# A graph attention layer and a routed expert layer in fp32: expert weights split early, and a new order of a graph's work on four engines

## The chip, the cores and the metric

One core of one Trainium2 chip runs the kernel. The metric is the time of one execution on the device in microseconds (us). A core has five engines that take their instructions in program order, each from its own queue: TensorE (PE, and PEld for its weight loads), VectorE (DVE), ScalarE (ACT), GpSimd (POOL) and SyncE (SP, which here only issues DMAs). They meet through semaphores.

## The reference

Sixteen graphs of 512 nodes with 256 features pass a graph attention layer; all 8192 tokens then pass a mixture of eight experts, each token through the best two.

```python
x = x + gnn(layernorm(x), W, a, beta, adj)
x = x + ffn(layernorm(x), Wg, bg, W1, b1, W2, b2)

# gnn
h = x @ W;  s1, s2 = h @ a1, h @ a2
e = leaky_relu(s1[:, :, None] + s2[:, None, :], 0.2) * mask
out = elu(softmax(e, axis=2) @ h + beta * h)
# ffn: 8 experts, top 2
topk_vals, topk_idx = top_k(x @ Wg + bg, 2)
w = softmax(topk_vals)
h = x @ W1[e] + b1[e];  a, g = split(h)
out = sum over the two experts of w * ((silu(a) * g) @ W2[e] + b2[e])
```

## The kernel before

The program has two stages. The **graph stage** treats one graph after the other in a software pipeline written out by hand: `graph_steps` calls a function `step(G)` on each engine, and in step i, `G[0]` is graph i, `G[1]` graph i-1, down to `G[4]`, graph i-4. The first six steps (0 to 5) and the last ones are written out, and the eight or ten between are a loop of two steps (`Fori`). In one step:

- `G[0]`: the graph's rows are transposed on PE (`transpose_x`), copied by ACT (`xT`), multiplied with the weights in four tiles of 128 nodes (`project`), and scaled by ACT into `hs`; `spread_s2` puts s2 into a PSUM bank. The next graph's layer norm starts on DVE (`moments1`), its root on POOL (`rstd1`).
- `G[1]`: for each of four tiles ACT forms the scores (`plus_s1`, tile `at_s`), DVE the leaky ReLU (`leaky`) and mask and row maximum (`scores`, tile `em`), ACT the exponential (`probs`, tile `pb`). PE transposes it (`transpose_p`), ACT copies it (`pT`), PE multiplies it with `hs` (`attend`, bank 7), and DVE scales the result into `zb` (`attended`). The buffers `at_s`, `em`, `pb` and `pT` are double; bank 7 is single, so each `attend` waits for the `attended` before it. POOL prepares `zb` (line 489). These tiles reach over into the next step (`G[2]`).
- `G[2]`, `G[3]`: ELU and residual (`xr`, `ez`, `x1`), second layer norm (`moments2`, `shift2`, `normalise_x1`), transposes for the gate.
- `G[4]`: gate logits, the two best experts, the rank of each token in its expert's list (`ranks`, `ranked`, `slots`). POOL then scatters the rows with eight indirect DMAs (line 528) into `expert_rows`.

The expert weights are also split in this stage, one of 16 units per step: SP loads a unit into `wst1` and `wst2` once the unit before is done (`wlo_done`), ACT writes the high fp16 half (`whi`, lines 843 and 844), POOL scales the staging tile in place (lines 505 and 506) and subtracts the high half (lines 514 and 515) into `w1l` and `w2l`.

The **expert stage** follows when the last graph's rows are scattered. SP reads tiles of 256 rows (line 418), PE multiplies them with three products of halves, and POOL adds results to the output. It takes the weights from the four arrays w1h, w1l, w2h, w2l, which it reads only now.

In the order of each engine a step is a loop over `t` in 0 to 3, with conditions that say which piece stands in which quarter.

Of the kernel before, what the change touches and what calls it, by code (L numbers as in the profile page):

```python
# [29 lines left out]
P = 128  # L30
# [15 lines left out]
def build_gat_moe(nc, x, adj, gW, ga, gbeta, Wg, bg, W1, b1, W2, b2, out):  # L46
# [146 lines left out]
    with ExitStack() as ctx:  # L193
# [15 lines left out]
        w_in = sem("w_in")  # L209
# [64 lines left out]
        wsc_done = sem("wsc_done")  # L274
# [24 lines left out]
        REST = 3 + NI  # L299
# [37 lines left out]

        def late(G):

            return not G[1]  # L340
# [3 lines left out]
        def _(sp):  # L344
# [4 lines left out]
            def more_constants():  # L349

                for i in range(2):
                    sp.dma_start(adj_nat[i], adj_v[:, 2 * i:2 * i + 2, :]).then_inc(adj_in, 16)
                sp.dma_start(wg[:, :, :], Wg.rearrange("(k p) e -> p k e", p=P)).then_inc(rest_in, 16)
# [3 lines left out]
                sp.dma_start(b2b[:, :, :], b2.rearrange("e c -> (e c)").partition_broadcast(P)).then_inc(rest_in, 16)  # L357
# [7 lines left out]
            def step(G):  # L365
                if G[0]:
                    q, s = G[0]
                    b = 2 * q + s
                    if not isinstance(b, int) or b + 1 < B:
# [6 lines left out]
                    wait(sp, wlo_done, 2 * b)  # L376
                    sp.dma_start(wst1[:, :], W1_v[b]).then_inc(w_in, 16)
                    sp.dma_start(wst2[:, :, :], W2_v[b]).then_inc(w_in, 16)
                    if isinstance(b, int) and b == 0:
                        more_constants()  # L380
                    if isinstance(b, int) and b == 1:
                        padding()
# [53 lines left out]
        def _(pool):  # L436
# [43 lines left out]
            def step(G):  # L480
                if G[1]:
                    q, s = G[1]
                    b = 2 * q + s

                    pool.wait_ge(h_sb, NI * b + NI)
                    wait(pool, rl_done, b - 1)
                    wait(pool, ez_done, b - 1)
                    pool.nop(nofuse=True)
                    pool.tensor_scalar(zb[s][:, :, :], hs[s][:, :, 2:C + 2], betat[:, 0:1], -1.0, ALU.mult, ALU.add).then_inc(bh_done, 1)
                if G[3]:  # L490
                    q, s = G[3]
                    b = 2 * q + s
                    pool.wait_ge(ln2_mv, NI * b + NI)
                    pool.nop(nofuse=True)
                    pool.tensor_scalar(ve2[:, :], mv2[:, :, 1], EPS, 1.0 / (SX * SX), ALU.add, ALU.mult).then_inc(ve2_done, 1)
                    pool.wait_ge(ve2_done, b + 1)
                    wait(pool, xn2_done, NI * b)
                    pool.tensor_tensor(rs2[:, :], ve2[:, :], halfs[:, :], ALU.pow).then_inc(rs2_done, 1)
                if G[0]:
                    q, s = G[0]  # L500
                    b = 2 * q + s

                    pool.wait_ge(whi_done, 2 * b + 2)
                    pool.nop(nofuse=True)
                    pool.tensor_scalar(wst1[:, :], wst1[:, :], SW, 1.0, ALU.mult, ALU.mult).then_inc(wsc_done, 1)
                    pool.tensor_scalar(wst2[:, :, :], wst2[:, :, :], SW, 1.0, ALU.mult, ALU.mult).then_inc(wsc_done, 1)
                if next_graph(G) and not G[4] and G[1]:
                    rstd1(*next_graph(G))
                if G[0]:
                    q, s = G[0]  # L510
                    b = 2 * q + s
                    pool.wait_ge(wsc_done, 2 * b + 2)
                    pool.nop(nofuse=True)
                    pool.tensor_tensor(w1l[:, b, :], wst1[:, :], w1h[:, b, :], ALU.subtract).then_inc(wlo_done, 1)
                    pool.tensor_tensor(w2l[:, bass.ds(b * KC, KC), :], wst2[:, :, :], w2h[:, bass.ds(b * KC, KC), :], ALU.subtract).then_inc(wlo_done, 1)
                if next_graph(G) and G[4]:
                    rstd1(*next_graph(G))
                if G[4]:
                    q, s = G[4]
                    b = 2 * q + s  # L520

                    pool.wait_ge(slot_done, b + 1)
                    pool.wait_ge(xn2_done, NI * b + NI)
                    pool.wait_ge(ed_done, b + 1)
                    pool.nop(nofuse=True)
                    for k in range(2):
                        for n in range(NI):
                            pool.indirect_dma_start(  # L528
                                out=rows_d, out_offset=bass.IndirectOffsetOnAxis(ap=slot[s][:, k * NI + n:k * NI + n + 1], axis=0),
                                in_=xn2[s][:, n, :], in_offset=None).then_inc(scattered[s], 16)  # L530
# [26 lines left out]
        def _(pe):  # L557
            def step(G):
                for t in range(NI):
                    if t == 2 and G[4] and not late(G):  # L560
                        ranks(G[4], rank_ps[0])
                    if m := tile_at(G, t, 3):
                        attend(*m)
                    if m := tile_at(G, t, 2):
                        transpose_p(*m)
                    if t == 1 and G[4] and late(G):
                        ranks(G[4], rank_ps[1])
                    if t == 0 and G[4]:
                        gate(G[4])
                    if t == 1 and G[0]:  # L570
                        transpose_x(G[0])
                    if t == 2 and G[0]:
                        project(G[0], 0)
                    if t == 3 and G[0]:
                        project(G[0], 2)
                    if t == 3 and G[3]:
                        transpose_x1(G[3])
                    if t == 3 and G[0]:
                        spread_s2(G[0])
# [12 lines left out]
            def project(front, n0):  # L592
# [5 lines left out]
                for n in range(n0, n0 + 2):  # L598

                    wait(pe, h_sb, NI * b + n - 1)  # L600
                    if n == 0:

                        wait(pe, lg_done, b - 3)
                    for k in range(KC):
                        i_ = pe.matmul(bank[3 + n % 2][:, 0:C + 2], xT[:, k, n * P:(n + 1) * P], wxc[:, k, :],  # L605
                                       start=(k == 0), stop=(k == KC - 1))
                    i_.then_inc(h_ps, 1)
# [135 lines left out]

            pe.wait_ge(table, 3)
# [27 lines left out]
        def _(sc):  # L772
# [4 lines left out]
            def step(G):  # L777
                for t in range(NI):
                    if m := tile_at(G, t, 1):
                        probs(*m)  # L780
                    if t < NI - 1 and G[1]:
                        plus_s1(G[1], t + 1)
                    if m := tile_at(G, t, 2):
                        probs_t(*m)
                    if t == 1 and G[4]:
                        q, s = G[4]
                        sc.wait_ge(d_done, 2 * q + s + 1)
                        act_(meta(xn2[s], ED), meta(xn2[s], ED), ACT.Exp).then_inc(ed_done, 1)
                    if t == (1 if G[4] else 2) and G[0]:
                        whi(2 * G[0][0] + G[0][1])  # L790
                    if t == 1 and G[0]:
                        q, s = G[0]
                        b = 2 * q + s
                        for k in range(KC):
                            sc.wait_ge(t1_done, KC * b + k + 1)

                            wait(sc, h_ps, NI * b)
                            act_(xT[:, k, :], bank[k][:, :], ACT.Copy).then_inc(xT_sb, 1)
                    if t == 3 and G[2]:
                        q, s = G[2]  # L800
# [468 lines left out]
```

## Time and profile before

| | |
|---|---|
| median of 3 runs | 1016.83 us (1016.28 to 1018.95) |
| the profiled execution | 1017.02 us |
| its span, first to last instruction | 1015.3 us |
| graph stage, to the first load of expert rows | 403.29 us |
| expert stage | 612.01 us |

The span is 1.7 us shorter than the profiled execution's own time. Busy time of an engine is a union of its instructions; on PE the end of an instruction is modelled, and it overlaps the next one.

### The profile page before, as it was taken

To read this page: it belongs to the slowest core of one execution; us is meant where nothing else is said; L and a number is where in the kernel's file an instruction comes from. 1 tells how busy PE (TensorE), PEld (TensorE's weight loads), DVE (VectorE), ACT (ScalarE), POOL (GpSimd) and SP (SyncE) were. 2 spreads that over 40 slices of the span, in tenths; PEclk is the share of its full clock that TensorE was granted. 3 is DMA by queue.
4 is the path that set the end of the run, shared out by engine and by line. 5 is a ranking of instruction groups with operands and counts; after the bars stand their busy time and mean duration, and the time that the engine had idled before them with its cause. 6 is when DMAs were issued, how large, how long until landed. Compare 5 with 4: busy or idle time off the path is not lost. (4 is left out here: it accounts for less than half of the span.)

```text
span 1015.3 us, 28687 instructions
## 1 busy us (share of the span) xinstructions
PE 905.9 (89%) x7082; PEld 800.5 (79%) x7083; DVE 728.1 (72%) x2381; ACT 507.2 (50%) x1092; POOL 520.8 (51%) x437
## 2 busy tenths in 40 slices
PE   4778889998898852899999999999999999999994
PEld 3667777777777752799999999999999999999994
DVE  4677888898888853477777777677777676777773
ACT  3566667777667641344444444444444444444441
POOL 5466888888888675033333333333333333333333
PEclk9898988899888975899999999999999999999997
DMA  5513544345543245043443433333344333334333
GB/s 199 167 66 126 186 165 146 135 143 177 184 166 120 84 148 188 23 64 64 65 65 63 63 66 63 62 62 62 62 65 69 64 62 62 62 63 66 63 62 37
DMA packets 53902, 98.01 MB, mean 97 GB/s; under 512 B 7984, under 2 KB 30832, under 8 KB 53744
## 3 DMA queue, kind: packets, MB, share of 16 engines
q0 software_dynamic: 26592, 35.67, 20.6%
q1 hardware_dynamic: 26864, 61.74, 19.1%
q10 hardware_dynamic: 416, 0.26, 0.1%
q8 instruction: 12, 0.20, 0.1%
q14 instruction: 18, 0.15, 0.0%
HBM read 50.94 MB, written 46.70 MB: 96 GB/s over the span
## 5 line engine op out<-in xcount | busy, mean ns | idle before, releaser
L542 POOL DMA_INDIRECT out_dram<-ys,tok x142 | 221.3, 1559 | 389.5 <-DVE ys L1226 348.5
L723 PE MATMUL bank<-xsT,w1h 128*128 128x256 f16 x2272 | 342.6, 274 | 3.3 <-DVE xsT L1177 3.3
L893 ACT ACTIVATE sil<-bank,b1T 128x256 f32<-128x256 f32 x284 | 133.9, 471 | 311.0 <-PE bank L723 294.0
L723 PEld LDWEIGHTS bank<-xsT,w1h 128*128 x2272 | 222.9, 98 | 30.4 <-issue 3.9
L1186 DVE SCALAR_TENSOR_TENSOR act<-bank,b1S,sil 128x256 f32<-128x256 f32 x284 | 134.3, 483 | 119.0 <-ACT sil L893 56.7
L723 PE MATMUL bank<-xsT,w1l 128*128 128x256 f16 x1136 | 217.6, 273 | 0.0
L637 PE MATMUL bank<-hs,pT 128*128 128x257 f32 x512 | 145.1, 433 | 35.0 <-DVE zb L1045 33.6
L528 POOL DMA_INDIRECT expert_rows<-xn,slot x128 | 139.0, 1086 | 44.9 <-issue 38.9
L736 PE MATMUL bank<-w2l,ah 128*128 x568 | 154.8, 273 | 0.0
L736 PE MATMUL bank<-w2h,ah 128*128 x568 | 154.8, 273 | 0.0
L736 PE MATMUL bank<-w2h,al 128*128 x568 | 154.8, 273 | 0.0
L637 PEld LDWEIGHTS bank<-hs,pT 128*128 128x128 f32 x512 | 105.2, 214 | 53.7 <-issue 35.6
L723 PEld LDWEIGHTS bank<-xsT,w1l 128*128 x1136 | 111.5, 98 | 13.2
L907 ACT ACTIVATE ah<-act 128x256 f16<-128x256 f32 x284 | 109.8, 413 | 20.1 <-DVE act L1186 18.5
L1213 DVE SCALAR_TENSOR_TENSOR al<-act,ah 128x256 f16<-128x256 f32 x284 | 112.5, 416 | 5.8 <-ACT ah L907 5.7
L1021 DVE SCALAR_TENSOR_TENSOR at_s<-at_s 128x512 f32<-128x512 f32 x64 | 69.3, 1082 | 37.0 <-ACT at_s L853 37.0
L867 ACT ACTIVATE pT<-bank 128x512 f32<-128x512 f32 x64 | 38.1, 595 | 70.2 <-PE bank L625 70.2
L605 PE MATMUL bank<-wxc,xT 128*128 128x258 f32 x256 | 64.5, 396 | 5.5 <-ACT hs L817 3.5
L860 ACT ACTIVATE pb<-em,nmax 128x512 f32<-128x512 f32 x64 | 46.4, 725 | 31.6 <-DVE nmax L1052 31.6
L736 PEld LDWEIGHTS bank<-w2l,ah 128*128 128x128 f16 x568 | 55.6, 98 | 6.4
L736 PEld LDWEIGHTS bank<-w2h,al 128*128 128x128 f16 x568 | 55.6, 98 | 6.4
L736 PEld LDWEIGHTS bank<-w2h,ah 128*128 128x128 f16 x568 | 55.6, 98 | 5.7
(130 smaller groups left out, 1276.7 us busy)
## 6 DMA issues: line engine op xcount, KB each, us to landing
xs<-expert_rows SPq DMA_DIRECT2D x71, 260.0 KB
xt<-in_x_dram SPq DMA_DIRECT2D x16, 512.0 KB, 4.7
wst<-in_L_ffn_W_dram SPq DMA_DIRECT2D x16, 512.0 KB
xr<-in_x_dram SPq DMA_DIRECT2D x16, 512.0 KB, 3.3
out_dram<-xr SPq DMA_DIRECT2D x16, 512.0 KB, 4.6
wst<-in_L_ffn_W_dram SPq DMA_DIRECT2D x16, 256.0 KB
expert_rows<-pad SPq DMA_DIRECT2D x9, 260.0 KB, 3.2
out_dram<-ys,tok POOLq DMA_INDIRECT x142, 3.8
```

The costliest lines, as they stand in the source:

```text
L528: pool.indirect_dma_start(out=rows_d, out_offset=bass.IndirectOffsetOnAxis(ap=slot[s][:, k * NI + n:k * NI + n + 1], axis=0), in_=xn2[s][: ...
L542: pool.indirect_dma_start(out=acc_d, out_offset=bass.IndirectOffsetOnAxis(ap=tok[s][:, j:j + 1], axis=0), in_=ys[s][:, j, :], in_offset=No ...
L605: i_ = pe.matmul(bank[3 + n % 2][:, 0:C + 2], xT[:, k, n * P:(n + 1) * P], wxc[:, k, :], start=(k == 0), stop=(k == KC - 1))
L637: i_ = pe.matmul(bank[7][:, 0:C + 1], pT[i % 2][:, j, :], hs[s][:, j, 2:C + 3], start=(j == 0), stop=(j == NI - 1))
L723: i_ = pe.matmul(o, w[:, e * KC + k, f:f + P], xsT[s][:, h * KC + k, :], start=(n_ == 0), stop=(n_ == 3 * KC - 1))
L736: i_ = pe.matmul(bank[6 + s][:, j * C:(j + 1) * C], a[s][:, k, j * P:(j + 1) * P], w[:, e * KF + k, :], start=(n_ == 0), stop=(n_ == 3 * K ...
L860: act_(pb[i % 2][:, :], em[i % 2][:, :], ACT.Exp, bias=nmax[:, i % 2, :]).then_inc(p_done, 1)
L893: act_(sil[m % 2][:, :], bank[2 + m][:, 0:T], ACT.Silu, bias=b1T[:, bass.ds(e * MT + m, 1)], scale=1.0 / (SX * SW)).then_inc(sil_done, 1)
L907: act_(ah[s][:, m, :], act[m % 2][:, :], ACT.Copy, scale=SA / (SX * SW)).then_inc(ah_done, 1)
L1021: ve.scalar_tensor_tensor(at_s[i % 2][:, :], at_s[i % 2][:, :], ALPHA, at_s[i % 2][:, :], ALU.mult, ALU.max).then_inc(lr_done, 1)
L1186: ve.scalar_tensor_tensor(act[m % 2][:, :], bank[2 + m][:, T:2 * T], b1S[:, bass.ds(e * MT + FA + m, 1)], sil[m % 2][:, :], ALU.add, ALU.m ...
L1213: ve.scalar_tensor_tensor(al[s][:, m, :], act[m % 2][:, :], SA / (SX * SW), ah[s][:, m, :], ALU.mult, ALU.subtract).then_inc(al_done, 1)
```

## The change

The graph stage is written anew in two respects; what is computed stays, and the expert stage's order is the same.

First, the weights. `SPLIT` puts 4, 3, 3, 3, 2 and 1 units in steps 0 to 5, and none later. A unit is staged where no half is written yet: the last four units' places in `w1h`/`w2h` and `w1l`/`w2l` serve as four staging slots (`SLOT` 0 to 3), the old staging tiles as a fifth, for the last two units. ACT writes the high half as before. The low half is now one DVE instruction for each of the two arrays (`weights_low`, a multiply and a subtract together); POOL does nothing for the weights. SP issues five units' loads at the start, behind and around the adjacency matrix, and others in groups ahead of the next graph's rows. The b2 broadcast moves from step 0 to step 5.

Second, the order. The loop over `t` is replaced by a written list on PE, ACT, DVE and POOL. The one-graph pieces are the same; `project` and the `hs` copies are now four pieces of one tile each and no longer two pairs.

```diff
+        SPLIT = (0, 4, 7, 10, 13, 15, 16)
+        SLOT = (0, 1, 2, 3, 0, 1, 2, 3, 0, 1, 2, 3, 1, 3, 4, 4)
+        def staged(u):
+            if SLOT[u] == 4:
+                return wst1[:, :], wst2[:, :, :]
+            w1, w2 = ((w1h, w2h), (w1l, w2l))[SLOT[u] // 2]
+            c = NCH - 4 + 2 * (SLOT[u] % 2)
+            return (w1[:, c:c + 2, :].bitcast(F32).rearrange("p a f -> p (a f)"),
+                    w2[:, c * KC:(c + 2) * KC, :].bitcast(F32).rearrange("p (k a) f -> p k (a f)", k=KC))
...
+            def load_weights(u):
+                v = max([v for v in range(u) if SLOT[v] == SLOT[u]], default=-1)
+                wait(sp, wlo_done, 2 * (v + 1))
+                w1, w2 = staged(u)
+                sp.dma_start(w1, W1_v[u]).then_inc(w_in[SLOT[u]], 16)
+                sp.dma_start(w2, W2_v[u]).then_inc(w_in[SLOT[u]], 16)
+            LOADS = (0, 1, 2, 3, 14), (4, 5, 6), (7, 8, 9), (10, 11, 12), (13,), (15,)
...
@@ gpsimd step
-                    pool.tensor_scalar(wst1[:, :], wst1[:, :], SW, 1.0, ALU.mult, ALU.mult).then_inc(wsc_done, 1)
-                    pool.tensor_scalar(wst2[:, :, :], wst2[:, :, :], SW, 1.0, ALU.mult, ALU.mult).then_inc(wsc_done, 1)
...
-                    pool.tensor_tensor(w1l[:, b, :], wst1[:, :], w1h[:, b, :], ALU.subtract).then_inc(wlo_done, 1)
-                    pool.tensor_tensor(w2l[:, bass.ds(b * KC, KC), :], wst2[:, :, :], w2h[:, bass.ds(b * KC, KC), :], ALU.subtract).then_inc(wlo_done, 1)
...
                 if G[3]:
+                    rstd2(*G[3])
+                if G[1]:
+                    scaled_h(*G[1])
+                if next_graph(G) and G[1]:
                     rstd1(*next_graph(G))
                 if G[4]:
+                    scatter(*G[4], 1)
+                if G[4]:
+                    scatter(*G[4], 0)
...
@@ vector step, new
+                if G[3]:
+                    x1(*G[3])
+                if m := tile_at(G, 0, 4):
+                    attended(*m)
+                if G[3]:
+                    moments2(*G[3])
+                if G[1]:
+                    leaky(G[1], 0)
...
+            def weights_low(u):
+                w1, w2 = staged(u)
+                ve.wait_ge(whi_done, 2 * u + 2)
+                ve.nop(nofuse=True)
+                ve.scalar_tensor_tensor(w1l[:, u, :], w1, SW, w1h[:, u, :], ALU.mult, ALU.subtract).then_inc(wlo_done, 1)
+                ve.scalar_tensor_tensor(w2l[:, u * KC:(u + 1) * KC, :], w2, SW, w2h[:, u * KC:(u + 1) * KC, :], ALU.mult, ALU.subtract).then_inc(wlo_done, 1)
```

On POOL, one step of the loop, before (names with a number are the two buffers of a pair; `DMA expert_rows` is the scatter, eight DMAs):

```order
L489 TENSOR_SCALAR zb_89<-hs_87,betat 128x1024
L495 TENSOR_SCALAR ve_104<-mv_102 128x4
L498 TENSOR_TENSOR rs_107<-ve_104,halfs 128x4
L505 TENSOR_SCALAR wst_62<-wst_62 128x1024
L506 TENSOR_SCALAR wst_63<-wst_63 128x512
L514 TENSOR_TENSOR w1l<-wst_62,w1h 128x1024
L515 TENSOR_TENSOR w2l<-wst_63,w2h 128x512
L457 TENSOR_SCALAR ve_103<-mv_100 128x4
L461 TENSOR_TENSOR rs_106<-ve_103,halfs 128x4
L528 DMA expert_rows<-xn_83,slot_121 67840x260 x8
```

The same step of POOL with the change:

```order
L543 TENSOR_SCALAR ve_104<-mv_102 128x4
L546 TENSOR_TENSOR rs_107<-ve_104,halfs 128x4
L537 TENSOR_SCALAR zb_89<-hs_87,betat 128x1024
L495 TENSOR_SCALAR ve_103<-mv_100 128x4
L499 TENSOR_TENSOR rs_106<-ve_103,halfs 128x4
L556 DMA expert_rows<-xn_83,slot_121 67840x260 x8
```

The four weight instructions are gone, and the second norm's root now stands ahead of `zb`.

On ACT, step 0, from the first transposed rows to the first scores, before (`w1h` and `w2h` are a unit's high halves, `hs` the four tiles of the projection):

```order
L798 ACTIVATE xT<-bank 128x512 x2
L843 ACTIVATE w1h<-wst_62 128x1024
L844 ACTIVATE w2h<-wst_63 128x512
L817 ACTIVATE hs_86<-bank,rs_105 128x258 x4
L853 ACTIVATE at_s_91<-bank,hs_86 128x512
```

The same place of ACT with the change:

```order
L882 ACTIVATE xT<-bank 128x512 x2
L926 ACTIVATE w1h<-w1h 128x1024
L927 ACTIVATE w2h<-w2h 128x512
L900 ACTIVATE hs_86<-bank,rs_105 128x258
L926 ACTIVATE w1h<-w1l 128x1024
L927 ACTIVATE w2h<-w2l 128x512
L900 ACTIVATE hs_86<-bank,rs_105 128x258 x3
L936 ACTIVATE at_s_91<-bank,hs_86 128x512
```

Here units 1 and 2 stand among the `hs` tiles; unit 0 now stands ahead of `xT`, and unit 3 follows the scores.

On PE, one step of the loop from the first attention product on, before (`hs,pT` is `attend`, `idf,pb` is `transpose_p`, `wxc,xT` is `project`, `wg,x2T` the gate, `idf,xt` is `transpose_x`):

```order
L662 MATMUL bank<-wg,x2T 128x8 x8
L637 MATMUL bank<-hs_86,pT_97 128x257 x4
L625 MATMUL bank<-idf,pb_96 128x128 x4
L589 MATMUL bank<-idf,xt_64 128x128 x4
L637 MATMUL bank<-hs_86,pT_98 128x257 x4
L625 MATMUL bank<-idf,pb_95 128x128 x4
L605 MATMUL bank<-wxc,xT 128x258 x4
L637 MATMUL bank<-hs_87,pT_97 128x257 x4
```

```order
L704 MATMUL bank<-wg,x2T 128x8 x8
L632 MATMUL bank<-idf,xt_65 128x128 x4
L679 MATMUL bank<-hs_87,pT_97 128x257 x4
L667 MATMUL bank<-idf,pb_96 128x128 x4
L667 MATMUL bank<-idf,pb_95 128x128 x4
L647 MATMUL bank<-wxc,xT 128x258 x2
L679 MATMUL bank<-hs_86,pT_98 128x257 x4
L647 MATMUL bank<-wxc,xT 128x258 x2
L667 MATMUL bank<-idf,pb_96 128x128 x4
L647 MATMUL bank<-wxc,xT 128x258 x2
L679 MATMUL bank<-hs_87,pT_97 128x257 x4
L647 MATMUL bank<-wxc,xT 128x258 x2
```

The second list is the change's. Between two `attend` there is now always other PE work, and the projection is spread over the second half of the step in single tiles.

## Rows read from the trace of the kernel before

**Rows 1.** The page's head: the span of the profiled execution.
```profile
span 1015.3 us, 28687 instructions
```

**Rows 2.** Stretches: us, busy PE, PEld, DVE, ACT, POOL, granted clock, DMA share, GB/s.
```profile
0.00:19.96 19.96, 9.08 (x40) 7.08 (x41) 6.08 (x29) 6.68 (x13) 9.11 (x26) 1.00 0.67 241
19.96:122.51 102.55, 79.49 (x413) 66.80 (x412) 77.93 (x237) 67.13 (x122) 64.74 (x57) 0.90 0.36 123
122.51:339.22 216.71, 191.63 (x1051) 165.68 (x1051) 186.91 (x663) 151.50 (x281) 182.08 (x170) 0.89 0.45 154
339.22:403.29 64.07, 33.31 (x186) 28.50 (x185) 38.19 (x176) 22.05 (x40) 43.54 (x45) 0.71 0.41 148
403.29:1015.30 612.01, 592.34 (x5396) 532.43 (x5396) 418.96 (x1278) 259.82 (x639) 221.33 (x142) 0.98 0.38 62
```

**Rows 3.** DVE's groups, 122.51:339.22: count, busy us, mean ns, idle before.
```profile
L1021 DVE SCALAR_TENSOR_TENSOR at_s<-at_s 128x512 f32<-128x512 f32 x41 | 48.5, 1182 | 16.8 <-ACT at_s L853 16.8
...
L988 DVE SCALAR_TENSOR_TENSOR xr<-zb,xr 128x1024 f32<-128x1024 f32 x10 | 12.3, 1225 | 0.1
...
L1120 DVE TENSOR_TENSOR macc<-macc,msum 128x8 bf16<-128x8 bf16 x10 | 9.9, 990 | 0.0
```

**Rows 4.** Order of time, POOL and DVE: start us, us, idle before.
```profile
158.12 2.13 POOL L514 TENSOR_TENSOR w1l<-wst,w1h 128x1024 f32 x1 [0.25 <-POOL wst L506]
...
158.36 2.44 DVE L1021 SCALAR_TENSOR_TENSOR at_s<-at_s 128x512 f32<-128x512 f32 x1
...
166.55 1.90 POOL L528 DMA_INDIRECT expert_rows<-xn,slot  x1 [0.30 <-issue]
...
305.92 0.71 DVE L1033 CUSTOM_DVE_ANT_0 em<-at_s,mask 128x512 f32<-128x512 f32 x1 [0.17 <-DVE at_s L1021]
...
339.22 0.69 DVE L1021 SCALAR_TENSOR_TENSOR at_s<-at_s 128x512 f32<-128x512 f32 x1 [2.13 <-ACT at_s L853]
...
389.90 0.16 DVE L1120 TENSOR_TENSOR macc<-macc,msum 128x8 bf16<-128x8 bf16 x1
```

**Rows 5.** POOL's groups in the stretch 122.51:339.22.
```profile
L528 POOL DMA_INDIRECT expert_rows<-xn,slot x82 | 91.0, 1110 | 24.7 <-issue 23.6 <-ACT xn L837 1.1
L514 POOL TENSOR_TENSOR w1l<-wst,w1h 128x1024 f32 (+1 forms) x10 | 21.3, 2130 | 2.3 <-POOL wst L506 2.0
L515 POOL TENSOR_TENSOR w2l<-wst,w2h 128x512 f32 (+1 forms) x10 | 16.1, 1610 | 0.0
L489 POOL TENSOR_SCALAR zb<-hs,betat 128x1024 f32<-128x1024 f32 x10 | 11.3, 1125 | 0.5
...
L505 POOL TENSOR_SCALAR wst<-wst 128x1024 f32<-128x1024 f32 x10 | 10.7, 1068 | 3.0 <-ACT w2h L844 2.5
```

**Rows 6.** PE's largest group in the same stretch.
```profile
L637 PE MATMUL bank<-hs,pT 128*128 128x257 f32 x321 | 93.0, 440 | 18.6 <-DVE zb L1045 18.5
```

**Rows 7.** PE in order of time: `attend` of one tile, twice.
```profile
288.43 1.90 PE L637 MATMUL bank<-hs,pT 128*128 128x257 f32 x8
...
300.46 3.50 PE L637 MATMUL bank<-hs,pT 128*128 128x257 f32 x8 [1.74 <-DVE zb L1045]
```

**Rows 8.** The first graph's mask on POOL, in order of time.
```profile
13.73 4.39 POOL L470 TENSOR_SCALAR mask<-xr 128x512 f32<-128x512 f32 x4 [5.58 <-DMA xr<-in_adj_dram]
```

**Rows 9.** ACT's groups of the high halves, whole span.
```profile
L843 ACT ACTIVATE w1h<-wst 128x1024 f32 (+1 forms) x16 | 16.8, 1048 | 4.0 <-DMA wst<-in_L_ffn_W_dram 4.0
...
L844 ACT ACTIVATE w2h<-wst 128x512 f32 (+1 forms) x16 | 9.9, 618 | 0.0
```

**Rows 10.** The end of the graph stage, in order of time.
```profile
377.33 1.04 POOL L498 TENSOR_TENSOR rs<-ve,halfs 128x4 f32<-128x4 f32 x1
...
390.12 0.16 DVE L1126 SCALAR_TENSOR_TENSOR slot<-ixf,rkr 128x8 int32<-128x8 f32 x1
...
391.09 0.96 POOL L528 DMA_INDIRECT expert_rows<-xn,slot  x1 [0.30 <-issue]
...
403.29 0.92 SPq L418 DMA_DIRECT2D xs<-expert_rows  x2
```

More of the change, by code:

```diff
@@ L208, in build_gat_moe @@
         xr_in = [sem(f"xr_in{i}") for i in range(2)]
-        w_in = sem("w_in")
+        w_in = [sem(f"w_in{i}") for i in range(5)]
+        b2_in = sem("b2_in")
         adj_in = sem("adj_in")
@@ L490, in step @@
[L490 to L498, printed above, removed]
@@ new lines, in step, with gap_exp, evict_xT @@
+                if G[3]:
+                    evict_x2T(*G[3])
+                if G[0]:
+                    plus_s1(G[0], 0)
+                for u in weight_units(G)[3:4]:
+                    weights_high(u)
+            def gap_exp(q, s):
+                sc.wait_ge(d_done, 2 * q + s + 1)
+                act_(meta(xn2[s], ED), meta(xn2[s], ED), ACT.Exp).then_inc(ed_done, 1)
+            def evict_xT(q, s):
+                b = 2 * q + s
+                for k in range(KC):
+                    sc.wait_ge(t1_done, KC * b + k + 1)
+                    wait(sc, h_ps, NI * b)
+                    act_(xT[:, k, :], bank[k][:, :], ACT.Copy).then_inc(xT_sb, 1)
@@ L830, in normalise_x1, with evict_x2T @@
+            def evict_x2T(q, s):
+                b = 2 * q + s
+                for k in range(KC):
+                    sc.wait_ge(t2_done, KC * b + k + 1)
+                    wait(sc, gate_done, b)
+                    act_(x2T[:, k, :], bank[k][:, :], ACT.Copy).then_inc(x2T_sb, 1)
             def normalise_x1(q, s):
@@ new lines, in step @@
+                if m := tile_at(G, 1, 4):
+                    attended(*m)
+                if G[4]:
+                    logits(G[4])
+                if G[4]:
+                    maxima(G[4])
+                if G[1]:
+                    scores(G[1], 1)
+                if G[1]:
+                    negate(G[1], 1)
+                if G[4]:
+                    experts(G[4])
+                for u in weight_units(G)[0:1]:
+                    weights_low(u)
+                if G[4]:
+                    choices(G[4])
@@ new lines, in step @@
+                if G[4]:
+                    one_hots(G[4])
+                if m := tile_at(G, 2, 4):
+                    attended(*m)
+                if G[4]:
+                    chosen(G[4])
+                if G[4] and late(G):
+                    ranked(G[4], rank_ps[1])
+                if G[4] and late(G):
+                    slots(G[4])
+                if G[1]:
+                    leaky(G[1], 2)
+                if next_graph(G):
+                    moments1(*next_graph(G))
+                if G[1]:
+                    scores(G[1], 2)
@@ new lines, in step @@
+                if G[1]:
+                    negate(G[1], 2)
+                if G[3]:
+                    shift2(*G[3])
+                if next_graph(G):
+                    moments1_end(*next_graph(G))
+                if G[4] and not late(G):
+                    ranked(G[4], rank_ps[0])
+                if m := tile_at(G, 3, 4):
+                    attended(*m)
+                if G[4] and not late(G):
+                    slots(G[4])
+                if G[1]:
+                    leaky(G[1], 3)
```

341 lines of the change are left out of this document (178 added, 163 removed).

## The prediction

> **What bounds the kernel now.** I read the profile from the outside in. The page's head gives the span, 1015.3 us [rows 1]; the profiled execution took 1017.02 us, 1.7 us more, and the median of the runs shown is 1016.83 us, so the sum below is made against 1017.02 and read as if against the median. The busy times by stretch [rows 2] divide the span. The expert stage takes 612.0 us of it with PE busy for 592.3 us: its order is untouched and its input is the same, so it stays at 612.0. The graph stage takes 403.3 us, and all that the change can win is there. I cut it at the first leaky ReLU of a step on DVE: 20.0 us until step 1 begins, 102.6 us for steps 1 to 5, 216.7 us for the ten steps 6 to 15 (21.67 us each), and 64.1 us from step 16 to the first load of expert rows.
>
> In the ten steps DVE is busy 18.69 us of 21.67, PE 19.16, POOL 18.21 and ACT 15.15 [rows 2]. Two engines are near full, so the reader should ask how much of that is work. The groups of DVE [rows 3] and four of its instructions in order of time [rows 4] say that some is not: a leaky ReLU takes 0.69 us when it runs alone (start 339.22) and 2.44 us beside POOL's subtraction (158.36 against 158.12 to 160.25), where it ends 0.55 us after POOL has ended. Its mean over the ten steps is 1.18 us. So two-input instructions of DVE stand still while POOL works on the weights. The cost is 4 x (1.18 - 0.69) = 2.0 us a step, and 0.99 - 0.16 = 0.8 us for the tiny sum into `macc`: 2.8 us a step in which DVE is called busy and does nothing. The work itself is 18.69 - 2.8 = 15.9 us. The other 2.98 us are waits, of which 16.8 / 10 = 1.7 us wait for the scores that ACT makes [rows 3].
>
> For PE, the wait in front of `attend` for DVE's `zb` is 18.5 / 10 = 1.85 us a step [rows 6]; after it the same tile took 3.50 us where it takes 1.90 us without a wait [rows 7]. The granted clock in the ten steps is 0.89 [rows 2]: 0.11 x 21.67 x 2 = 4.8 us a step at 1.2 GHz, the rest at 2.4, which costs at most 2.4 us. So PE's work at the full clock is about 19.16 - 2.4 = 16.8 us. DVE, at 15.9 us and some gaps, and PE, at 16.8 us, are the two floors.
>
> **Steps 6 to 15.** The change removes POOL's four weight instructions from each step: 2.13 + 1.61 + 1.07 us [rows 5], and line 506, for which I take half of line 505, 0.5 us: 5.3 us. POOL has slack anyhow, so this is worth only what it held up: DVE's 2.8 us. It takes 1.05 + 0.62 = 1.67 us off ACT [rows 9], which does not bound. POOL still has `zb`, 1.13 us [rows 5], which can block DVE as well: between nothing and 1.1 us a step. In the new lists it falls where DVE's `attended` and gate pieces stand, of which the former read PSUM, so I take half, 0.6 us.
>
> The order is the other part. I wrote one step down on four engines, each instruction with its duration from the trace, starting at DVE's `x1`. DVE then does its 15.9 us without waiting for another engine: the scores of `plus_s1` are two places earlier on ACT than needed, `attend` of each tile is over 0.7 us or more before DVE comes to it, `normalise_x1` waits for `shift2` but nothing of the next 2 us waits for it. What stays are gaps between two DVE instructions that depend on each other, 0.17 us each [rows 4]; about seven stand side by side: 1.2 us. The bounds for this term are nothing and today's 3.0 us of waits. Sum: 15.9 + 1.2 + 0.6 = **17.7 us a step**, above PE's 16.8. PE has work between any two `attend` now, so I expect no wait of 1.85 us and with it little time at the low clock. Ten steps take 177 us and not 216.7: **-39.7 us**. With both terms at their bounds a step takes 16.8 (PE's floor) to 20.0 us, -49 to -17 us.
>
> A rule of the Trainium skill speaks against this part. The page "Perfetto Trace Analysis", section "Optimizing Scalar/DVE Operations", warns that GpSimd and DVE share an SBUF read port, so that moving operations from one to the other might not help. The trace agrees that they block each other. If the rule held for the whole move, the 2.8 us a step would stay, which is rival C below, 1005 us; by the rows the move costs DVE 30.7 us once (below) and frees 16 x 2.8 = 45 us.
>
> **Steps 0 to 5.** DVE gets 16 units of two instructions. A multiply-and-subtract over 1024 columns is priced by line 988, the same instruction at that width, 1.23 us [rows 3]; one over 512 by the lone leaky ReLU, 0.69 us [rows 4]: 1.92 us a unit, 30.7 us in all. ACT does ten units more in these steps than before, 16.7 us [rows 9].
>
> Step 0: the adjacency matrix has landed at 13.7 us, since POOL then starts on the mask [rows 8]. Units 1, 2 and 3 follow it in SP's queue, 768 KB each; at 241 GB/s, the rate of this stretch [rows 2], a unit takes 3.3 us, at a 20% better rate 2.7 us. With 2.7 they land at 16.4, 19.1 and 21.8 us. ACT's list puts unit 1 ahead of the first `hs` tile and unit 2 behind it, each 1.67 us, so the scores come at about 24 us, unit 3's high half is done at 25.8 and DVE's low half at 27.7. Only then can DVE start step 1: 27.7 and not 20.0 us. (At 3.3 us a unit: 29.)
>
> Step 1 has no second norm and no experts: four tiles at 1.75 us, the next layer norm 1.7 us, three units 5.8 us: 14.4 us. Step 3 is a full step less the routing, 15.9 - 2.4 + 1.8 of gaps, + 5.8 = 21.1 us; step 2 also lacks `x1` and its moments, 2.7 us: 18.4 us. Step 4 is 17.7 + 3.8 = 21.5, step 5 17.7 + 1.9 = 19.6 us. Step 6 begins at 27.7 + 14.4 + 18.4 + 21.1 + 21.5 + 19.6 = **122.7 us**, as against 122.5. So the weights cost nothing here, because DVE was busy only 78 of 102.6 us [rows 2] and what blocked it goes too. If a group of units holds up a graph's rows behind it in SP's queue, each time by 3.3 us, five steps lose 16 us; if DVE fits its units into its waits, they win 10.
>
> **Step 16 to the end of the stage.** POOL sets this stretch: eight scatters at (91.0 + 24.7) / 82 = 1.41 us are 11.3 us [rows 5] and are the same. The last graph goes from the root at 377.33 to `slots` at 390.12 and the last scatter from 391.09 to the load at 403.29 [rows 10], 26.0 us with the same pieces. I leave 64.1 us as 63.6, since POOL enters the stretch without the weights behind it. The moved b2 broadcast and the new wait for it cost nothing: it is asked for in step 5, some 280 us before its use.
>
> **Sum.** 122.7 + 177 + 63.6 + 612.0 = 975.3 us of span, + 1.7 = **977 us**, 3.9% below 1017.
>
> **The rivals.**
> (A) PE's clock still falls in each step. For it: it falls in each step now, and PE at 16.8 of 17.7 us leaves room for a wait. Against it: what falls with it is one wait of 1.85 us, and that has other work in front of it now. A step is then 16.8 + 2.4 = 19.2 us, + 15: 992 us.
> (B) The first six steps are longer by DMA and by ACT's list: ACT stands in front of unit loads with `hs` behind it. At 16 us lost, 993 us.
> (C) The lock stays: DVE's two-input instructions meet `zb` and the scatters instead, 2.8 us a step are not won, a step is 17.7 + 2.8 = 20.5 us: 1005 us. Against it: the leaky ReLU at 339.22 took its 0.69 us [rows 4] in the midst of a graph's scatters. The page "SBUF — State Buffer" of the Trainium skill, section "SBUF: two separate sides", has the lock as exclusive for a whole instruction, and for two-input DVE instructions only against a GpSimd instruction that reads SBUF; by that rule `zb` alone is left, as taken above.
> (D) Slower. POOL now has the second norm's root behind all eight scatters of the step before, and `slots` needs `shift2`, which needs the root: a loop of scatters, root 1.3 us, then 2.1 us of DVE up to `slots`. Today's scatter makes it 11.3 + 3.4 = 14.7 us, hidden. A scatter beside a two-input DVE instruction took 1.90 us [rows 4]; if all eight did, with 0.3 us between them and a gate delay as the DVE list holds them, 17.6 + 3.4 + 2.5 = 23.5 us a step, + 58: 1035 us. It decides from 17.7 + 40 / 10 = 21.7 us a step on, that is 2.0 us a scatter where the mean is 1.41.
>
> **How the numbers follow.** Forecast (a step of 17.0 to 18.5 us, 965 to 986 us) 0.57; A 0.22; B 0.12; C 0.04; D 0.05. The predicted time is the forecast's, 977. The range leaves out D, C and half of what lies under 17.2 us a step: 964 to 998. About 0.3%, 3 us, is what a measurement of this kernel can tell from no change. Faster holds all of the forecast, A and B and most of C: 0.93; same 0.02; slower 0.05.
>
> **What would show it.** Steps 6 to 15: 17.7 us each from one `leaky` of tile 0 to the next; leaky ReLU's mean near 0.75 us, `macc` at 0.16; PE's wait for `zb` under 0.5 us a step and a granted clock near 1.00; DVE over 90% busy. Step 1's first leaky ReLU at 27.7 us. The last stretch within 2 us of 64. The expert stage 612 us. I am wrong if the clock in the ten steps stays near 0.9, if DVE still waits for ACT there, or if DVE waits for rows of `xt` in steps 1 to 4.

## The result and the profile after

The changed kernel takes 971.47 us (median of 4 runs, 970.41 to 971.89) against 1017.03 us (4 runs, 1016.28 to 1018.95): a ratio of 0.955, 95% interval 0.953 to 0.956. It is 45.6 us faster; 977 us was forecast, with a range of 964 to 998.

The head of the profile after, with the granted clock by slice (a fortieth of the span each), answers [rows 1]:

```profile
span 969.8 us, 28611 instructions
...
PEclk9799999999999659999999999999999999999997
```

The stretches of the changed kernel, cut at the same places as [rows 2]; the columns are span, busy PE, PEld, DVE, ACT, POOL, granted clock, DMA share and GB/s:

```profile
0.00:27.99 27.99, 11.56 (x40) 8.60 (x41) 15.02 (x37) 11.50 (x19) 13.14 (x28) 0.85 0.81 287
27.99:120.33 92.34, 76.38 (x415) 63.86 (x416) 87.84 (x266) 77.02 (x136) 34.18 (x31) 0.93 0.54 190
120.33:295.33 175.00, 169.68 (x1052) 146.85 (x1051) 156.42 (x663) 137.92 (x261) 146.16 (x129) 1.00 0.41 148
295.33:357.16 61.83, 32.37 (x183) 27.93 (x181) 34.49 (x171) 21.75 (x40) 44.16 (x44) 0.70 0.41 145
357.16:969.80 612.64, 592.88 (x5396) 532.72 (x5396) 421.82 (x1278) 262.56 (x639) 220.69 (x142) 0.98 0.37 61
```

Ten steps now take 175.0 us and not 216.7; PE is busy in 169.7 of them, at the full clock throughout. That stretch gave 41.7 of the 45.5 us of span. Steps 1 to 5 gave 10.2 and the last stretch 2.2; the start cost 8.0 and the expert stage 0.6.

DVE's groups of the ten steps after (count, busy us, mean ns, idle before and what ended it). They answer [rows 3]: L1147 was L1021, L1107 was L988, L1246 was L1120.

```profile
L1147 DVE SCALAR_TENSOR_TENSOR at_s<-at_s 128x512 f32<-128x512 f32 x40 | 27.4, 684 | 0.0
...
L1107 DVE SCALAR_TENSOR_TENSOR xr<-zb,xr 128x1024 f32<-128x1024 f32 x10 | 12.2, 1217 | 0.0
...
L1121 DVE SCALAR_TENSOR_TENSOR nm<-mv,rs 128x4 f32<-128x4 f32 x10 | 1.6, 163 | 10.6 <-POOL rs L546 10.6
L1246 DVE TENSOR_TENSOR macc<-macc,msum 128x8 bf16<-128x8 bf16 x10 | 1.6, 158 | 0.0
```

The leaky ReLU's mean is down from 1182 to 684 ns and `macc` from 990 to 158. The wait of 16.8 us for ACT's scores is gone, and a new one has come, of 10.6 us, in front of `nm` (in `shift2`), for POOL's root `rs` of the second norm.

POOL's groups of the same stretch, which answer [rows 5]:

```profile
L556 POOL DMA_INDIRECT expert_rows<-xn,slot x81 | 100.1, 1236 | 24.3 <-issue 23.3 <-ACT xn L916 1.1
L499 POOL TENSOR_TENSOR rs<-ve,halfs 128x4 f32<-128x4 f32 x9 | 18.6, 2068 | 1.4 <-POOL ve L495 1.4
L546 POOL TENSOR_TENSOR rs<-ve,halfs 128x4 f32<-128x4 f32 x10 | 13.3, 1333 | 0.8
L537 POOL TENSOR_SCALAR zb<-hs,betat 128x1024 f32<-128x1024 f32 x10 | 11.2, 1124 | 1.0
```

POOL is busy 146.2 us, and 24.3 us more lie in front of scatters, 0.3 us at each, in which POOL waits for nothing that the profile shows. That is 170 of 175 us, most of the rest are small gaps between dependent pieces, and its waits for other engines are 1.1 us in ten steps: its list is as long as the step. It was so before too: 182.1 us busy [rows 2], 24.7 in front of scatters and 5.8 in front of `zb` and two of the weight pieces [rows 5] are 213 of 216.7.

PE's largest group, which answers [rows 6]; the wait for DVE's `zb` is 0.5 us a step and not 1.85:

```profile
L679 PE MATMUL bank<-hs,pT 128*128 128x257 f32 x322 | 78.8, 387 | 5.3 <-DVE zb L1171 5.0
```

POOL and DVE after, in order of time (start us, us, engine, line), for comparison with [rows 4]:

```profile
145.73 1.63 POOL L546 TENSOR_TENSOR rs<-ve,halfs 128x4 f32<-128x4 f32 x1
145.78 0.68 DVE L1159 CUSTOM_DVE_ANT_0 em<-at_s,mask 128x512 f32<-128x512 f32 x1
...
149.03 3.37 POOL L499 TENSOR_TENSOR rs<-ve,halfs 128x4 f32<-128x4 f32 x1 [0.17 <-POOL ve L495]
149.10 0.69 DVE L1147 SCALAR_TENSOR_TENSOR at_s<-at_s 128x512 f32<-128x512 f32 x1
149.70 1.22 DVE L1107 SCALAR_TENSOR_TENSOR xr<-zb,xr 128x1024 f32<-128x1024 f32 x1
...
150.84 0.69 DVE L1159 CUSTOM_DVE_ANT_0 em<-at_s,mask 128x512 f32<-128x512 f32 x1
...
164.79 1.04 POOL L546 TENSOR_TENSOR rs<-ve,halfs 128x4 f32<-128x4 f32 x1
```

By these rows POOL is now the one that stands still. The second norm's root over four numbers takes 1.04 us alone (164.79) and 1.63 us with a two-input DVE instruction beside it (145.73); the root of the next graph's first norm (line 499, the first root from here on) takes 3.37 us with three of them (149.03). But such a neighbour does not always cost POOL time. Of the nine first roots in the ten steps four took 3.37 us and five 1.01 to 1.04, and all nine had the same leaky ReLU and the same sum into `xr` beginning behind them. In the kernel before, eight of the ten second roots had DVE's mask instruction (line 1033) beside them, the one that goes with 1.63 us here, and all ten took 1.04 to 1.05 us.

### The profile page after: what moved, and what is told of

Its sections match the earlier page's. It is cut to its first block and busy times, and to the rows that moved or that the text cites. A ratio compares the mean times of both kernels' runs of the same rounds, so it can differ in the third digit from the quotient of the medians.

```text
span 969.8 us, 28611 instructions
## 1 busy us (share of the span) xinstructions
PE 882.9 (91%) x7082; PEld 780.0 (80%) x7083; DVE 715.6 (74%) x2413; ACT 510.7 (53%) x1092; POOL 458.3 (47%) x373
## 5 line engine op out<-in xcount | busy, mean ns | idle before, releaser
L556 POOL DMA_INDIRECT expert_rows<-xn,slot x128 | 155.1, 1211 | 43.2 <-issue 38.8
L679 PE MATMUL bank<-hs,pT 128*128 128x257 f32 x512 | 127.4, 392 | 15.4 <-DVE zb L1171 14.6
L679 PEld LDWEIGHTS bank<-hs,pT 128*128 128x128 f32 x512 | 93.7, 192 | 34.3 <-issue 19.9
L990 ACT ACTIVATE ah<-act 128x256 f16<-128x256 f32 x284 | 109.7, 414 | 20.3 <-DVE act L1313 20.2
L647 PE MATMUL bank<-wxc,xT 128*128 128x258 f32 x256 | 69.1, 395 | 4.5 <-ACT hs L900 3.8
L750 PE MATMUL bank<-idf,xs 128*128 128x128 f32 x284 | 43.1, 275 | 15.7 <-DMA xs<-expert_rows 15.7
L647 PEld LDWEIGHTS bank<-wxc,xT 128*128 128x128 f32 x256 | 47.6, 197 | 11.9 <-issue 4.9
L1304 DVE TENSOR_TENSOR xsT<-bank,xsT 128x512 f16<-128x512 f32 x71 | 48.3, 681 | 12.0 <-ACT xsT L968 12.0
```

Source lines behind the costliest of these rows:

```text
L556: pool.indirect_dma_start(out=rows_d, out_offset=bass.IndirectOffsetOnAxis(ap=slot[s][:, k * NI + n:k * NI + n + 1], axis=0), in_=xn2[s][: ...
L679: i_ = pe.matmul(bank[7][:, 0:C + 1], pT[i % 2][:, j, :], hs[s][:, j, 2:C + 3], start=(j == 0), stop=(j == NI - 1))
L750: i_ = pe.transpose(bank[s][:, (k * JT + j) * P:(k * JT + j + 1) * P], xs[s][:, j, k * P:(k + 1) * P], idf[:, :])
L990: act_(ah[s][:, m, :], act[m % 2][:, :], ACT.Copy, scale=SA / (SX * SW)).then_inc(ah_done, 1)
L1304: ve.tensor_tensor(xsT[s][:, KC:2 * KC, :].rearrange("p c r -> p (c r)"), bank[s][:, :], xsT[s][:, 0:KC, :].rearrange("p c r -> p (c r)"), ...
```

## The experiments

Each kernel was timed in 3 rounds, the two with small expected effects (`zb_act`, `later_zb`) in 5. The table puts all of them side by side, cut at the first leaky ReLU of a step and at the first load of expert rows; us of each profiled execution, medians and ratios with their 95% interval of the timed runs.

| kernel | median | ratio | step 1 at | steps 1–5 | one of 6–15 | step 16 on | experts |
|---|---|---|---|---|---|---|---|
| before | 1017.03 | 1 | 20.0 | 102.6 | 21.67 | 64.1 | 612.0 |
| changed | 971.47 | 0.955 (0.953–0.956) | 28.0 | 92.3 | 17.50 | 61.8 | 612.6 |
| old_order | 1049.88 | 1.030 (1.027–1.033) | 26.4 | 134.0 | 21.17 | 65.1 | 611.4 |
| old_order_fill | 1051.03 | 1.032 (1.028–1.036) | 26.9 | 135.3 | 21.17 | 63.6 | 612.1 |
| old_weights | 1024.47 | 1.005 (1.003–1.007) | 20.2 | 102.1 | 22.46 | 65.3 | 612.9 |
| pool_plus | 999.27 | 0.981 (0.978–0.983) | 26.7 | 95.9 | 19.38 | 67.8 | 611.9 |
| zb_act | 968.10 | 0.952 (0.950–0.953) | 27.8 | 92.2 | 17.23 | 61.8 | 612.6 |
| shift_later | 966.23 | 0.949 (0.948–0.951) | 26.6 | 92.7 | 17.08 | 62.4 | 612.4 |
| later_zb | 965.37 | 0.948 (0.947–0.950) | 26.3 | 93.5 | 16.91 | 62.4 | 611.8 |
| later_plus | 985.90 | 0.968 (0.967–0.970) | 28.2 | 94.6 | 18.16 | 67.0 | 612.6 |
| split3 | 982.10 | 0.964 (0.962–0.966) | 24.5 | 107.2 | 17.50 | 61.7 | 612.2 |
| low_on_pool | 1004.89 | 0.987 (0.986–0.989) | 23.1 | 128.4 | 17.84 | 61.0 | 612.3 |

**One part of the change alone, twice.** `old_order` keeps the new weights and goes back to the loop over `t` (the PE list shown; the other three likewise):

```diff
-                if m := tile_at(G, 1, 3):
-                    attend(*m)
-                if m := tile_at(G, 1, 2):
-                    transpose_p(*m)
...
+                for t in range(NI):
...
+                    if m := tile_at(G, t, 3):
+                        attend(*m)
+                    if m := tile_at(G, t, 2):
+                        transpose_p(*m)
...
+                    if t == 2 and G[0]:
+                        project(G[0], 0)
+                        project(G[0], 1)
```

> The changed kernel with the order of before on PE, ACT, DVE and POOL: the weights are split in the first six steps with DVE's low halves, one unit per quarter of a step. Theory L (the lock: POOL's weight instructions held DVE up 2.8 us a step): steps 6 to 15 fall from 21.67 to about 18.9 us, DVE's waits for ACT and PE's wait for zb stay, the clock stays near 0.9; total about 990 us. Theory O (the order and the clock gave the most): what DVE no longer loses turns into waits, the step stays at 20.5 us or more, total 1005 us or more. Theory Q (POOL's queue, 18.2 us busy and 2.5 us of issue gaps in 21.67 us, was the bound): the step falls to what the next engine allows, 18 to 19 us, as by L.

It is 33 us slower than before, and the step is 21.17 us: theory O, the order, and not L or Q. The stretch of steps 6 to 15, and its waits (us in total, times, longest):

```profile
160.40:372.05 211.65, 186.88 (x1051) 162.76 (x1051) 163.22 (x663) 139.14 (x261) 135.06 (x129) 0.90 0.35 123
```

```profile
DVE at_s L1078 <- ACT at_s L897: 43.8, 11, 4.4
...
PE bank L666 <- DVE zb L1102: 18.9, 10, 2.0
```

DVE's busy time falls from 186.9 us [rows 2] to 163.2, and its wait for ACT's scores rises from 16.8 [rows 3] to 43.8: what the lock (the time that a two-input instruction of DVE stands still beside POOL's work) gave back became a wait. A step is 0.5 us shorter, no more. In steps 1 to 5 the units cost 31.5 us, since they stand in lists whose engines wait for each other; DVE's longest wait there is for ACT's high halves, and the changed kernel has no such wait in these steps:

```profile
DVE w1l L1044 <- ACT w2h L888: 25.1, 7, 5.3
```

`old_weights` keeps the new lists and puts the weights back, one unit a step, on POOL between the roots:

```diff
+                    pool.tensor_scalar(wst1[:, :], wst1[:, :], SW, 1.0, ALU.mult, ALU.mult).then_inc(wsc_done, 1)
+                    pool.tensor_scalar(wst2[:, :, :], wst2[:, :, :], SW, 1.0, ALU.mult, ALU.mult).then_inc(wsc_done, 1)
...
+                    pool.tensor_tensor(w1l[:, b, :], wst1[:, :], w1h[:, b, :], ALU.subtract).then_inc(wlo_done, 1)
+                    pool.tensor_tensor(w2l[:, bass.ds(b * KC, KC), :], wst2[:, :, :], w2h[:, bass.ds(b * KC, KC), :], ALU.subtract).then_inc(wlo_done, 1)
```

> The changed kernel's order with the weights as before: one unit a step, high half on ACT after xT, scaled and subtracted on POOL. Theory L: DVE loses its 2.8 us, the step is 17.5 + 2.8 = 20.3 us, total about 1003 us. Theory Q: POOL needs 17.0 + 5.4 = 22.4 us a step, so it is slower than before: about 1025 us. Theory O: the order alone gives most of the gain, step under 19 us, total under 990 us.

It is 0.5% slower than before; the profiled execution, at 1027.3 us, is among the longest of its ten runs (1019.9 to 1027.4). Two DVE groups of its steps 6 to 15 say where the lock went:

```profile
L1091 DVE SCALAR_TENSOR_TENSOR xr<-zb,xr 128x1024 f32<-128x1024 f32 x10 | 21.9, 2185 | 0.0
...
L1223 DVE TENSOR_TENSOR macc<-macc,msum 128x8 bf16<-128x8 bf16 x10 | 6.8, 684 | 0.0
```

The leaky ReLU is free of it (693 ns), but the sum into `xr` takes 2185 ns and not 1225; in all DVE is busy 3.2 us a step more than in the changed kernel. POOL is busy 192.5 of 224.65 us, with 24.7 us in front of scatters, and waits for other engines only 2.1 us: full. The step of 22.46 us is the 22.4 of theory Q, POOL's queue. So each part alone gains nothing, and the two together gain 46 us. A fixed share for each part does not exist here.

**POOL's time in the old and in the new order.** `old_order_fill` adds five roots whose result is unused to each step of POOL in `old_order` (5.2 us), `pool_plus` two (2.1 us at 1.04 us each) to the changed kernel:

```diff
                 if G[4]:
+                    wait(pool, idle_done, 2 * (2 * G[4][0] + G[4][1]))
+                    for k in range(2):
+                        pool.tensor_tensor(idle[:, k, :], s_io[:, 1:NI + 1], s_io[:, 1:NI + 1], ALU.pow).then_inc(idle_done, 1)
                     scatter(*G[4], 1)
```

> As old_order, and POOL also makes five small powers of constants (128x4, about 1.04 us each, 5.2 us a step) where its weight instructions were, in each step; these touch 16 bytes a partition and nobody reads them. Theory L: DVE is still free, the step stays within 0.5 us of old_order's. Theory Q: the step goes back to about 21 us, total within 10 us of before, though nothing blocks DVE. A mean of leaky ReLU near 0.7 us by both.

> The changed kernel with two small powers of constants more on POOL in each step ahead of the scatters, 2.1 us. In the changed kernel POOL is busy 14.6 us of 17.47 and has 2.4 us of issue gaps. Theory Q (POOL's queue bounds the changed kernel too): 1.6 to 2.1 us a step longer, over 16 steps and the tail 25 to 35 us, total about 1000 us. Theory L with PE and DVE as the floors: under 0.5 us a step, total under 980 us.

In the old order 5.2 us more of POOL change nothing (21.17 us a step both times): in `old_order` POOL waited about 50 us of the ten steps for DVE, and the roots fill that. In the new order the two roots take 1.60 us each and the scatters 1.0 us a step less, so that POOL is busy 2.0 us more; this lengthens a step by 1.88, and DVE's wait for the root grows from 10.6 to 25.3 us, as the waits of `pool_plus` say:

```profile
DVE nm L1126 <- POOL rs L551: 25.3, 10, 4.0
```

So POOL's list bounds the changed kernel and did not bound the old order without weights.

**Taking POOL off DVE's way.** `zb_act` moves the scaling `zb` from POOL to ACT; `shift_later` leaves POOL's list alone and moves the DVE instruction that waits for its root:

```diff
                 if G[3]:
-                    shift2(*G[3])
...
+                    shift2(*G[3])
```

Here `shift2` goes behind the last moments and the ranking. In this kernel, as in `old_order`, `old_order_fill`, `later_zb`, `later_plus` and `split3`, each of the last four units' low halves, whose places are staging slots, also waits for the low halves before it.

> The changed kernel with the scaling of h into zb on ACT, ahead of the wait for the gap exponential, and no longer on POOL (1.12 us a step). Theory Q (the POOL queue, full to the last us in steps 6 to 15, bounds the changed kernel; the next floor is PE at 16.9 us busy of 17.47): the step falls from 17.47 to about 17.0 us, total 963 to 967 us. Rival R (POOL is full only because its scatters wait on something else, or ACT in its order is as near): no change within 2 us, or slower by ACT's 1.14 us in the step, up to 11 us more.

> The changed kernel with shift2 (which waits 1.06 us a step for POOL's root) behind the end of the next layer norm's moments and the ranks on DVE. Theory Q: DVE's wait moves or shrinks, but POOL does as much as before and x1 is normalised later, so nothing is won: within 3 us of 971, or slower by up to 8. Rival (the wait of DVE is on the path): 0.5 us a step, total about 964.

Both are faster than the changed kernel: 3.4 us and 5.2 us, a step of 17.23 and of 17.08 us. The stretch of `shift_later`, steps 6 to 15:

```profile
119.32:290.15 170.83, 167.61 (x1052) 146.92 (x1051) 159.88 (x664) 138.32 (x261) 140.59 (x129) 1.00 0.43 153
```

PE is busy 16.76 of 17.08 us a step. The 1.06 us a step that DVE stood for the root were worth 0.4. I had expected a win of nothing by the theory of the full list; of the two, the rival was right about the time. Why is not settled by this run, because POOL's own time fell with DVE's wait, from 146.2 to 140.6 us, although its instructions are the same. None of the nine first roots takes 3.37 us any more:

```profile
L499 POOL TENSOR_TENSOR rs<-ve,halfs 128x4 f32<-128x4 f32 x9 | 10.8, 1196 | 1.4 <-POOL ve L495 1.4
```

POOL waits for other engines 2.9 us in these ten steps, so its list, now shorter, is still nearly the step, and PE's work is nearly the step too. `zb_act` took 1.12 us off POOL's list and won 0.27 us a step, less than theory Q had (17.0 us a step, 963 to 967 us): it missed there, and the rival, no change within 2 us, missed as well. POOL now waits 14.1 us in ten steps for ACT and DVE, so its list no longer is the bound.

**Both together, and POOL's time again.**

> The later shift of the second norm (966.2 us alone) and the scaling of the scores on ACT (968.1 alone) together. PE was busy 16.75 to 17.0 us of each step of 17.08 and 17.23 in those two. Theory PE (with POOL's root and zb out of the way the step now ends at TensorE's own work): the two gains do not add, the step stays at 16.9 to 17.1 us and the time is 964 to 967 us. Rival, the two waits are separate and both were on the path: gains of 5.2 and 3.4 us add, a step of 16.75 us, 962 to 963 us. Rival, ACT becomes the bound because it takes the 1.1 us of zb and DVE's later shift makes normalise_x1 later: 969 us or more.

> The later shift, with the 2.1 us of useless pow that POOL did in an earlier run put into each step's POOL list again (result unused, the output is the same). Theory queue (POOL's own list is as long as the step even with DVE no longer waiting in line for the root; busy and issue gaps are 16.6 of 17.08 us): the step is 16.6 + 2.1 = 18.7 us or, with the waits as they are, up to 19.2, and the time is 966.2 + 16 to 21 = 983 to 990 us. Rival, loop: POOL bound the changed kernel only through the root that DVE stood waiting for, and with that wait gone the 2.1 us are hidden behind the scatters: 966 to 972 us.

`later_zb` takes 965.4 us, 0.9 under `shift_later`, inside the spread of either, and the two gains do not add, as theory PE had it. Its steps 6 to 15:

```profile
119.75:288.80 169.05, 166.36 (x1051) 146.86 (x1051) 157.64 (x663) 148.62 (x271) 135.59 (x119) 1.00 0.43 155
```

PE is busy 166.4 of 169.1 us, at the full clock. `later_plus` comes out at 985.9 us, in the range of theory queue, but its step is 18.16 us and not 18.7 or more. The rest is 4.6 us in the last stretch and 3.5 up to step 6. The time was right and the step was not. POOL's list is full there, with 0.3 us of waits for other engines in ten steps:

```profile
L530 POOL TENSOR_TENSOR idle<-s_io 128x4 f32<-128x4 f32 x20 | 26.0, 1314 | 0.0
```

The added roots take 2.6 us a step, but POOL is busy only 1.3 us more: scatters and second roots, slow beside DVE in `shift_later`, take 1.1 us a step less. Adding POOL's pieces up at fixed durations missed that.

**The first steps.** `split3` splits the units more evenly, `low_on_pool` gives the low halves of the first six steps to POOL, with the old four instructions:

```diff
-        SPLIT = (0, 4, 7, 10, 13, 15, 16)
+        SPLIT = (0, 3, 6, 9, 12, 15, 16)
```

```diff
+            def weights_low(u):
+                w1, w2 = staged(u)
...
+                pool.tensor_scalar(w1, w1, SW, 1.0, ALU.mult, ALU.mult).then_inc(wsc_done, 1)
+                pool.tensor_scalar(w2, w2, SW, 1.0, ALU.mult, ALU.mult).then_inc(wsc_done, 1)
...
+                pool.tensor_tensor(w1l[:, u, :], w1, w1h[:, u, :], ALU.subtract).then_inc(wlo_done, 1)
+                pool.tensor_tensor(w2l[:, u * KC:(u + 1) * KC, :], w2, w2h[:, u * KC:(u + 1) * KC, :], ALU.subtract).then_inc(wlo_done, 1)
```

> The changed kernel with the units spread 3, 3, 3, 3, 3, 1 over the first six steps and not 4, 3, 3, 3, 2, 1. Step 0 ends on unit 3's low half now, so step 1 begins 3 us earlier (25 and not 28.0 us); step 4 gets 1.9 us more of DVE. Expected: 1 to 2 us less in total, 969 to 971. Rival (step 1 waits for DMA of its units and rows): no change.

> The changed kernel with the low halves on POOL again (scale in place, subtract: 5.3 us a unit) but still in the first six steps, where POOL was busy only 32 of 89 us from 28.0 to 117.2 and DVE 85. The lock theory: each unit holds DVE up as before the change, 2.8 us against the 1.9 us that DVE spends now, and POOL needs 85 us for the 16 units: the six steps grow by 10 to 25 us, total 981 to 996. The rival (DVE is relieved of 30.7 us and POOL was idle): up to 15 us less, total 956 to 970.

`split3` begins step 1 3.5 us earlier and still loses 10.6 us, all of it in steps 1 to 5. Its waits from 24 us on, of DVE and of SP's queue:

```profile
DVE st L1008 <- DMA xt<-in_x_dram: 10.1, 2, 6.5
...
SPq L390 <- DVE w2l L1116: 44.2, 8, 10.9
```

In the changed kernel DVE never waits for rows of `xt` in these steps, and SP stands 32.2 us for low halves. This is rival B's mechanism: unit loads that wait for a slot hold the graph's rows behind them in SP's queue. The split of the change avoids it; this one, with the groups of loads left where they are, does not. `low_on_pool` shows it larger, and the lock with it:

```profile
DVE st L1025 <- DMA xt<-in_x_dram: 19.6, 3, 11.4
```

```profile
L1149 DVE SCALAR_TENSOR_TENSOR at_s<-at_s 128x512 f32<-128x512 f32 x20 | 25.9, 1296 | 13.4 <-ACT at_s L953 13.4
```

Its steps 1 to 5 take 128.4 us and not 92.3, and its 1004.9 us are more than I had allowed (981 to 996). POOL is busy 119.0 of the 128.4 us and waits 3.0 for DVE, so its list is nearly full as well; how much of the loss is SP's queue, the lock or POOL's list is not separated. From step 6 on it is the changed kernel again (step 6 still takes 21.3 us, the nine after it 17.45 each).

## Why the prediction came out

**The direction and the size.** The sum was 975.3 us of span, the trace has 969.8. By its terms, forecast and measured: step 1 at 27.7 and 28.0; steps 1 to 5 95.0 and 92.3; ten steps 177 and 175.0; the last stretch 63.6 and 61.8; experts 612.0 and 612.6. The mechanism that it named for DVE held: leaky ReLU at 684 ns (0.75 forecast), `macc` at 158, clock 1.00, PE's wait for `zb` at 0.5 us a step. DVE was to be over 90% busy and was 89%, and the last stretch missed its 64 us by 2.2 where 2 were allowed.

**"POOL has slack anyhow": wrong.** This step failed. It rested on POOL's busy time, 18.21 us of 21.67, without the 2.5 us a step in front of scatters and the small waits between dependent pieces, both of which stood in [rows 5]. With them POOL had nothing to spare before, and it has little after. With the weights on POOL the new order takes 22.46 us a step (`old_weights`), and in the new order two more roots, whose result is unused, lengthen the step (`pool_plus`). So taking 5.3 us off POOL was no mere lifting of a lock; it was the room without which the new order gave nothing. In the old order the same room gave 0.5 us a step, as the next bound, the order itself, lay at 21.17.

**"DVE then does its 15.9 us without waiting for another engine": wrong in one place.** A step is 15.64 us of DVE's work, 1.06 us of waiting for the second norm's root, and 0.8 us of gaps, 17.50 in all. Forecast were 15.9 + 1.2 + 0.6. The 0.6 us for `zb` was nothing: its ten executions took 1.12 us each, with none of DVE's long two-input instructions on SBUF beside any of them. The errors cancelled, which is luck. The wait that I had missed is rival D's loop at a small size: it named scatters, then the root, then `shift2`, and priced it as hidden by the mean scatter. It is not hidden; `shift_later` wins 0.4 us a step, from this wait or from the shorter first root.

**Steps 0 to 5.** Step 1 came at 28.0, with the scores at 24.0 and unit 3's high half done at 26.1, where 24 and 25.8 stood. The 20% better DMA rate was assumed; the stretch had 287 GB/s against 241. But ACT stood 1.9 and 1.2 us for PE's banks before the scores, which the working did not have, and unit 2 was in by 18.1 us and not at 19.1: here too errors cancelled. Steps 1 to 5 took 14.6, 19.0, 19.9, 20.2 and 18.7 us where 14.4, 18.4, 21.1, 21.5 and 19.6 stood; DVE was busy 87.8 of 92.3 us. "So the weights cost nothing here" fits the new order only, where step 6 begins at 120.3 us and not 122.5. In the old one the same units cost 31.5 us, which the prediction had no term for, since it priced the lists and the units apart.

**The rivals.** A (the clock falls, 992 us) did not come: the granted clock was 1.00. In `old_order` it stayed at 0.90, with the waits. B (16 us in the early steps) did not come, but its mechanism is real, as `split3` shows. C (the lock stays, 1005 us): the lock on DVE went, and by the overlaps it turned round. Of the ten second roots, the five with no two-input DVE instruction beside them took 1.04 us, the five with one 1.63; of the nine first roots, which all had one, four took 3.37 and five 1.01 to 1.04. Scatters took 1.24 us on average, and 0.96 in the two with none beside. Above the lone durations that is (9.3 + 2.9 + 22.6) / 10 = 3.5 us of POOL a step. In the kernel before, the scatters too lay above 0.96 us each, by 1.2 us a step. The Trainium skill's page "SBUF — State Buffer", section "SBUF: two separate sides", says of the pair of ports that whichever of the two starts first has it for the whole instruction. The trace agrees on the size for the four slow roots: 3.37 us are near 1.04 plus the 0.69 + 1.22 + 0.69 us of DVE beside it, 3.64, and DVE's three kept their time. On who loses it does not agree by the recorded starts: the root at 149.03 began 0.07 us before DVE's leaky ReLU and still lost, and the five quick roots began 0.07 to 0.14 us before theirs; no row shows when within an instruction the ports are taken. The prediction used the rule for DVE's losses alone and held that by it `zb` alone was left on POOL's side; the roots read `ve` and `halfs` from SBUF too, and POOL can be the one that loses.

**What stays open.** That the roots and scatters are slow because of DVE is read from overlaps. One run bears on it, `shift_later`: with POOL's instructions as they were and one small DVE instruction moved, the first root's mean fell from 2068 to 1196 ns, while the second's rose from 1333 to 1450. What decides which of the two engines loses is open. So is what sets the 21.17 us of the old order, and how the gain of `shift_later` divides between DVE's wait and POOL's first root. Nor was it tried whether POOL's 0.3 us in front of every scatter can go. The fastest kernel of the study, `later_zb` with 965.4 us, has PE busy in all but 0.3 us of a step. That PE's work is its bound is argued from this share, whose ends of instructions are modelled; no run made that work shorter.

## What to carry to other kernels

Add an engine's issue gaps and its waits on its own results to its busy time before you call it slack: POOL at 84% busy was full. When a change both frees an engine and reorders the work, try each half alone before you give it a price: here each half alone was no gain or a loss, and both together won 4.5%. When a lock between two engines goes, look at the other engine for its second half. And an engine whose instructions are held up by another has no fixed list time: two roots more cost POOL 2.0 us of busy time in one kernel and 1.3 in another.

## What the runs showed of the hardware

A root over 128x4 numbers on POOL took 1.04 us alone and up to 3.37 us beside two-input DVE instructions, but with the same neighbours it also took 1.01 to 1.04 us in five of nine. A scatter took 0.96 us alone and 1.24 on average. A scaling of 128x1024 numbers on POOL, beside DVE instructions that were short, read PSUM or had one input, kept its 1.12 us in ten of ten. TensorE held the full clock (2.4 GHz) for 175 us on end while it was busy 97% of the time. Its mean granted clock was 0.90 in `old_order`, where it waited 1.9 us a step for DVE's `zb`, and 0.96 in `pool_plus`, where it waited 1.8.
